# The last turns of a decoder's first token stage, written out in another order

**Trace summary.** How to read it: one execution, slowest core, us unless ns; L and a number is a source line. 1 busy time by engine, 2 the same in 40 slices (tenths; PEclk the granted TensorE clock), 3 DMA queues, 4 the chain that set the end, 5 groups by cost and what they waited for, 6 DMA issues and landing times.

```text
span 1037.9 us, 14162 instructions
## 1 busy us (share of the span) xinstructions
PE 984.7 (95%) x4804; PEld 608.5 (59%) x4820; DVE 612.8 (59%) x1760; ACT 534.4 (51%) x1348; POOL 209.7 (20%) x371
## 2 busy tenths in 40 slices
PE   7999999999999999997899999999998789989997
PEld 4444444444444444442677777777775466867885
DVE  2557454566455555454444888888886434456776
ACT  1555555555555555554354666675765222344552
POOL 0300000000000000010123343434432111125664
PEclk9999999999999999998999999999999989999999
DMA  9210100001013100001210112102001040101100
GB/s 331 95 37 21 36 21 18 24 21 36 21 36 82 36 21 21 1 21 62 85 51 15 38 51 72 51 1 72 1 12 51 0 147 21 46 31 37 41 31 31
DMA packets 25307, 47.40 MB, mean 46 GB/s; under 512 B 2301, under 2 KB 15764, under 8 KB 24340
## 3 DMA queue, kind: packets, MB, share of 16 engines
q1 hardware_dynamic: 25236, 46.50, 13.5%
HBM read 31.80 MB, written 14.68 MB: 45 GB/s over the span
## 4 chain that ended last, share of the span: by engine, by line
PE 46%; DVE 3%; ACT 1%; POOL 1%; issue 1%; POOLq 0%
PE t_ps_c L1192 7%; PE t_ps_w L1172 5%; PE t_ps_a L1147 5%; PE t_ps_o L1771 3%; PE t_ps_s L1753 3%; PE a_ps_s L689 3%; PE a_ps_o L710 3%; PE t_ps_w L1180 2%; PE t_ps_f L1788 2%; PE t_ps_x L1243 1%; PE t_ps_c L1227 1%; PE t_ps_h L1211 1%; PE a_ps_t L701 1%; PE t_ps_s L1761 1%; PE t_ps_h L1137 1%
## 5 line engine op out<-in xcount | busy, mean ns | idle before, releaser
L555 DVE CUSTOM_DVE_ANT_0 a_probs<-a_ps_s,a_hide 128x1024 f32<-128x1024 f32 (+7 forms) x256 | 183.8, 755 | 206.9 <-PE a_ps_s L437 206.9
L513 ACT ACTIVATE a_probs<-a_probs,a_negmax 128x1024 f32<-128x1024 f32 (+7 forms) x256 | 196.2, 768 | 212.6 <-DVE a_negmax L555 212.6
L437 PE MATMUL a_ps_s<-a_q_t,a_k_t 64*128 64x512 f32 (+3 forms) x768 | 160.5, 522 | 10.1 <-DVE a_negmax L555 10.1
L453 PE MATMUL a_ps_o<-a_probs,a_v_s 128*64 128x512 f32 (+3 forms) x768 | 140.3, 501 | 1.4 <-DVE a_v_s L567 1.2
L415 PE MATMUL a_ps_p<-a_xt,a_w 128*128 128x512 f32 x256 | 124.8, 621 | 7.4 <-DMA a_xt<-in_xt 6.4
L437 PEld LDWEIGHTS a_ps_s<-a_q_t,a_k_t 64*128 64x128 f32 x768 | 61.6, 187 | 83.1 <-issue 39.7
L453 PEld LDWEIGHTS a_ps_o<-a_probs,a_v_s 128*64 128x64 f32 x768 | 48.7, 137 | 85.3 <-issue 77.0
L415 PEld LDWEIGHTS a_ps_p<-a_xt,a_w 128*128 128x128 f32 x256 | 45.8, 193 | 82.6 <-issue 73.8
L153 POOL MEMSET x_vbd<- 128x6592 f32 x1 | 5.6, 5597 | 425.5 <-DVE a_v L546 425.5
L422 PEld LDWEIGHTS a_ps_p<-a_w,a_xt 128*128 128x128 f32 x512 | 60.8, 192 | 19.4 <-issue 19.4
L1172 PE MATMUL t_ps_w<-k_wk,t_nt 128*128 128x390 f32 (+1 forms) x192 | 70.6, 517 | 1.4 <-ACT t_nt L1328 1.3
(11 more groups left out here) (222 smaller groups left out, 1492.6 us busy)
## 6 DMA issues: line engine op xcount, KB each, us to landing
d_heads<-a_out SPq DMA_DIRECT2D x16, 512.0 KB, 2.8
t_heads<-d_heads SPq DMA_DIRECT2D x8, 1024.0 KB, 5.4
a_w<-in_a_w SPq DMA_DIRECT2D x8, 384.0 KB, 3.8
x_wkv<-in_w_t SPq DMA_DIRECT2D x2, 1024.0 KB, 11.9
t_xb<-in_x SPq DMA_DIRECT2D x8, 256.0 KB, 5.6
d_x<-t_x SPq DMA_DIRECT2D x4, 512.0 KB, 6.8
a_xb<-d_x SPq DMA_DIRECT2D x2, 1024.0 KB, 8.5
d_x<-a_x SPq DMA_DIRECT2D x16, 128.0 KB, 1.7
```

Of the source, the lines that this page charges most:

```text
L437: mm = pe.matmul(ps_s[:, h, lo:hi], k_t[rows, m % 2, q0:q0 + P], q_t[rows, m % 2, lo:hi], start=True, stop=True)
L453: mm = pe.matmul(ps_o[rows, lo:hi], v_s[:, j % PB, rows], probs[:, j % PB, h, lo:hi], start=j == 0, stop=last)
L513: nc.scalar.activation(probs[:, j % PB, h, kt * P:S], probs[:, j % PB, h, kt * P:S], ACT.Exp, bias=negmax[:, m % 2, j, h:h + 1], scale=-1. ...
L555: nc.vector.tensor_tensor_reduce(probs[:, j % PB, h, q0:S], ps_s[:, h, q0:S], hide[:, 0:S - q0], -1.0, 3.4e38, ALU.add, ALU.min, negmax[:, ...
```

**Old kernel.**

| | before |
|---|---|
| time, median of 3 runs | 1037.0 us (1036.07 to 1038.57) |
| the profiled execution: its time, its span | 1039.72 us, 1037.9 us |
| TensorE (PE) busy in the span | 984.7 us, 95% |
| VectorE, ScalarE, GpSimd busy | 612.8, 534.4, 209.7 us |
| PE busy in 790 to 800, 800 to 810, 810 to 820, 820 to 830 us | 8.67, 9.97, 6.75, 6.08 us |
| granted clock in the same stretches | 1.00, 1.00, 0.93, 0.84 |
| PE busy and granted clock, 830 to 850 us | 15.71 us, 0.77 |
| PE busy and granted clock, 850 to 870 us | 20.00 us, 1.00 |

**Computes.**

```python
x = _layernorm(x + _L0_attn_ref(x, ...))                # self attention, 16 heads, softmax over queries
x = _layernorm(x + _L0_xattn_ref(x, ctx_768, mask, ...))# 77 context keys + 1 null key, 16 heads
x = _layernorm(x + _L0_ffn_ref(x, w1, w2))              # bitlinear(gelu(bitlinear(x)))
x = _layernorm(x + _L1_attn_ref(x, ...))                # causal, one head of 256
x = _layernorm(x + _L1_xattn_ref(x, ctx_768, ...))
x = _layernorm(x + _L1_ffn_ref(x, ...))

def _quant_act(x):
    scale = 127.0 / clip(max(abs(x), axis=-1), EPS)
    return clip(round(x * scale), -128.0, 127.0) / scale

def _bitlinear(x, w):
    return einsum('bsi,oi->bso', _quant_act(x), _quant_weight(w))
```

**Modification.** The pipeline's loop ends with turn NT, and what followed is written out by hand on each engine. On TensorE the weighing of tile 15 comes straight after turn 16, in which tile 14 is weighed; it writes to the first bank of `ps_w` in place of `ps_c` (`cross`). The four projections are spread between the steps of tiles 13 to 15, the first score comes after tile 14's feed-forward, and the second one after tile 15's feed-forward. The waits on banks follow: the feed-forward of tiles 14 and 15 waits for the residual of the tile ahead, the third projection for the norm that reads the borrowed bank. VectorE, ScalarE and GpSimd get lists in the matching order.

```diff
--- before.py
+++ after.py
@@ -1039,6 +1039,9 @@
         vw, vw_out = t_.sem("t0_vw"), t_.sem("t0_vw_out")
         x3_st = t_.sem("t0_x3_st")
 
+        def cross(n):
+            return ps_c[:, 0:D] if n < NT - 1 else ps_w[:, 0, 0:D]
+
         def pieces():
 
             for i, (h, n) in enumerate(GROUPS):
@@ -1049,7 +1052,7 @@
             return (n - N_KV) % NP0, DC - 1 - (n - N_KV) // NP0
 
         def turns(turn):
-            for u in range(NT + FORWARD):
+            for u in range(NT + 1):
                 def at(step, lag, *more):
                     if 0 <= u - lag < NT:
                         step(u - lag, (u - lag) % G, *more)
@@ -1184,12 +1187,12 @@
                 pe.wait_ge(pt_out, n * NW + NW)
                 if n == 0:
                     pe.wait_ge(by_a, count[N - 1])
-                if n > 0:
+                if 0 < n < NT - 1:
                     pe.wait_ge(normed[CN], n)
-                if n >= FORWARD - WEIGH:
+                if FORWARD - WEIGH <= n < NT - 1:
                     pe.wait_ge(res3, n - 1)
                 for i, (c, w) in enumerate(BLK):
-                    mm = pe.matmul(ps_c[:, 0:D], pt[0:w, t % 2, i, :], keep.vw0[0:w, n // (NT // B), i, :],
+                    mm = pe.matmul(cross(n), pt[0:w, t % 2, i, :], keep.vw0[0:w, n // (NT // B), i, :],
                                    start=i == 0, stop=i == len(BLK) - 1)
                 mm.then_inc(o_s, 1)
 
@@ -1222,7 +1225,9 @@
 
             def feed_forward(n, t):
                 pe.wait_ge(hqt_out, n + 1)
-                pe.wait_ge(normed[CN], min(n + 2, NT))
+                pe.wait_ge(normed[CN], min(n + 2, NT - 1))
+                if n >= NT - 2:
+                    pe.wait_ge(res3, n)
                 for i in range(HID // P):
                     mm = pe.matmul(ps_c[:, 0:D], hqt[:, t % 2, i * P:(i + 1) * P], keep.w2q[:, i, :],
                                    start=i == 0, stop=i == HID // P - 1)
@@ -1233,6 +1238,8 @@
                     pe.wait_ge(ones, 2)
                 pe.wait_ge(normed[X3N], n + 1)
                 pe.wait_ge(xqt_out, min(n + 2, NT))
+                if n == NT - 1:
+                    pe.wait_ge(vw_out, n)
                 for e in range(DC):
                     mm = pe.transpose(ps_x[:, e * P:(e + 1) * P], x3[:, t, 3 + e * P:3 + (e + 1) * P], ident[:])
                 mm.then_inc(x3t, 1)
@@ -1248,15 +1255,6 @@
                     fold(n)
 
             def turn(at, u):
-                if u == NT + 1:
-                    pe.wait_ge(pt_out, NT * NW)
-                    pe.wait_ge(xnt_out, NT)
-                    nxt.project(pe, 0)
-                    nxt.project(pe, 1)
-                if u == NT + 2:
-                    nxt.score(pe, 0)
-                if u == NT + 3:
-                    nxt.score(pe, 1)
                 at(turn_hidden, FORWARD)
                 at(scores, SCORE)
                 at(out_projection, 0, 0)
@@ -1272,18 +1270,43 @@
                 if u == 2:
                     fold_all(N_VW + len(BLK), N)
                 at(hidden, HIDDEN)
-                if u == NT + 1:
-                    nxt.project(pe, 2)
                 at(turn_probs, SCORE)
                 at(turn_x3, FORWARD)
                 at(weigh, WEIGH)
                 if u > 0:
                     at(turn_queries, 0)
-                if u == NT + 1:
-                    nxt.project(pe, 3)
                 at(values, FORWARD)
 
+            def last(step, n, *more):
+                step(n, n % G, *more)
+
             turns(turn)
+            last(weigh, 15)
+            last(turn_hidden, 13)
+            pe.wait_ge(pt_out, NT * NW)
+            pe.wait_ge(xnt_out, NT)
+            nxt.project(pe, 0)
+            last(turn_x2, 14)
+            last(feed_forward, 13)
+            last(hidden, 14)
+            last(turn_x3, 13)
+            nxt.project(pe, 1)
+            last(values, 13)
+            pe.wait_ge(normed[CN], NT)
+            nxt.project(pe, 2)
+            last(turn_hidden, 14)
+            nxt.project(pe, 3)
+            last(turn_x2, 15)
+            last(hidden, 15)
+            last(feed_forward, 14)
+            nxt.score(pe, 0)
+            last(turn_x3, 14)
+            last(values, 14)
+            last(turn_hidden, 15)
+            last(feed_forward, 15)
+            nxt.score(pe, 1)
+            last(turn_x3, 15)
+            last(values, 15)
             pe.wait_ge(res3, NT)
             pe.wait_ge(vw_out, NT)
             pe.wait_ge(hqt_out, NT)
@@ -1374,8 +1397,6 @@
 
             def turn(at, u):
                 at(turned_hidden, FORWARD)
-                if u == NT + 3:
-                    nxt.exponential(act, 0)
                 at(exponentials, SCORE)
                 if u == 0:
                     take(0, N_VW - NP0)
@@ -1385,21 +1406,36 @@
                     take(N_VW + len(BLK), N)
                 at(turned_x2, HIDDEN)
                 at(hidden_values, HIDDEN)
-                if u == NT + 1:
-                    nxt.take_q(act, 0)
-                    nxt.take_q(act, 1)
                 at(turned_x3, FORWARD)
                 at(turned_probs, SCORE)
                 at(turned_queries, 0)
                 if u == 0:
                     take(N_VW - NP0, N_VW + 3)
-                if u == NT + 1:
-                    nxt.take_q(act, 2)
-                    nxt.take_q(act, 3)
                 at(values_out, FORWARD)
 
             null_values()
+            def last(step, n, *more):
+                step(n, n % G, *more)
+
             turns(turn)
+            last(turned_hidden, 13)
+            last(turned_x2, 14)
+            nxt.take_q(act, 0)
+            last(hidden_values, 14)
+            last(turned_x3, 13)
+            nxt.take_q(act, 1)
+            last(values_out, 13)
+            nxt.take_q(act, 2)
+            last(turned_hidden, 14)
+            nxt.take_q(act, 3)
+            last(turned_x2, 15)
+            last(hidden_values, 15)
+            last(turned_x3, 14)
+            last(values_out, 14)
+            last(turned_hidden, 15)
+            nxt.exponential(act, 0)
+            last(turned_x3, 15)
+            last(values_out, 15)
             nxt.exponential(act, 1)
             for n in range(NT - 4):
                 nxt.scalar(act, n)
@@ -1480,11 +1516,11 @@
 
             def cross_stats(n, t):
                 dve.wait_ge(o_s, n + 1)
-                norm_stats(CN, n, t, ps_c[:, 0:D])
+                norm_stats(CN, n, t, cross(n))
 
             def cross_norm(n, t):
                 dve.wait_ge(var[CN], n + 1)
-                nc.vector.scalar_tensor_tensor(cn[:], ps_c[:, 0:D], mv[:, CN, t, 0:1], keep.rows[:, 1, :],
+                nc.vector.scalar_tensor_tensor(cn[:], cross(n), mv[:, CN, t, 0:1], keep.rows[:, 1, :],
                                                ALU.subtract, ALU.mult).then_inc(normed[CN], 1)
 
             def residual_2(n, t):
@@ -1574,11 +1610,33 @@
                 at(cross_norm, WEIGH)
                 at(residual_2, WEIGH)
                 at(x2_stats, WEIGH)
-                if u == NT + 2:
-                    nxt.masked(dve, 0)
+
+            def last(step, n, *more):
+                step(n, n % G, *more)
 
             null_keys()
             turns(turn)
+            last(x2_of, 14)
+            last(quantise_x2, 14)
+            last(cross_stats, 15)
+            last(cross_norm, 15)
+            last(residual_2, 15)
+            last(x2_stats, 15)
+            last(residual_3, 13)
+            last(x2_of, 15)
+            last(hidden_max, 14)
+            last(x3_of, 13)
+            last(round_hidden, 14)
+            last(quantise_hidden, 14)
+            last(quantise_x2, 15)
+            last(residual_3, 14)
+            last(hidden_max, 15)
+            last(x3_of, 14)
+            last(round_hidden, 15)
+            last(quantise_hidden, 15)
+            nxt.masked(dve, 0)
+            last(residual_3, 15)
+            last(x3_of, 15)
             nxt.masked(dve, 1)
             for n in range(NT - 4):
                 nxt.vector(dve, n)
@@ -1617,7 +1675,14 @@
             nc.gpsimd.memset(nrm[:, :, D - 1:D], 1.0).then_inc(ones, 1)
             nc.gpsimd.memset(x3[:, :, 3:4], 1.0).then_inc(ones, 1)
             nc.gpsimd.memset(nxt.hide[:, 0:S - P], 0.0).then_inc(nxt.zeros, 1)
+            def last(step, n, *more):
+                step(n, n % G, *more)
+
             turns(turn)
+            last(rstd_of, 15, CN)
+            last(rstd_of, 15, X2N)
+            for n in (13, 14, 15):
+                last(rstd_of, n, X3N)
             pool.wait_ge(o_s, NT)
             folding.clear_operands()
             for n in range(NT - 3):
```

**Outcome.** The kernel now needs 0.53% less time.

The changed kernel took 1033.78 us (median of 10 runs, 1028.54 to 1035.93) against 1038.97 us for the kernel before, timed beside it (10 runs, 1036.07 to 1041.84): a ratio of 0.9947, 95% interval 0.9927 to 0.9966, or 5.5 us less (3.5 to 7.6; the medians are 5.2 us apart). The profiled executions have spans of 1037.9 and 1031.1 us; TensorE was busy 984.7 and 983.7 us of them.

A forecast was written before the change was run, and what follows sets the result against it. Bound by tile 15's chain to its turned x3 in the first stage's drain, where TensorE waits in order: 1.5 + 3.2 = 4.7 us, less 1 us for clock, about 3.7 us gained; 1033.3 us, range 1030.0 to 1036.2.

The forecast's parts named there:

- the earlier weighing of tile 15: In the first stage's drain: weighing about 9 us earlier, mostly not kept; quantised hidden layer turned at 819.7 us, gaining 1.5 us.
- the later second score: At tile 15's hidden layer: its turn no longer waits for the next stage's second score, gaining 3.2 us.
- The clock term: At the new TensorE gap at tile 13: may bring a low-clock stretch to a projection; 1 us taken off the gain.
- The path to slower: Behind the new gap: three projections and a score at half speed add 5.6 + 3.8 us, giving 1041.7 us; slower 0.07.
- The last norm: Tile 15's last norm on VectorE: 3.95 us beside GpSimd's clears, ending when they do, expected to stay.

**Why the prediction was right.**

Forecast was a gain of 3.7 us: 1.5 us from the earlier weighing of tile 15 and 3.2 us from the later second score, less 1 us for TensorE's clock. Measured were 5.5 us (3.5 to 7.6). That the predicted 1033.3 us lies so close to the measured 1033.78 us is luck in part: the gain was sized too small, and the kernel before came out at 1038.97 us in the longer series and not at 1037.0.

The traces are compared in the drain, in which the first stage runs out: from the start of tile 12's values to the start of the second turn of the next stage's attention probabilities. That took 49.54 us before and 43.54 us after, 6.0 us less.

- **The main cause is the place of the next stage's second score**, as the forecast said. Before, it stood ahead of the turn of tile 15's quantised hidden layer, which was ready 3.25 us before TensorE turned it (821.17 to 824.42 us), and tile 15 ends the stage. After, the score fills the gap in which TensorE waits for tile 15's last norm anyway (6.14 us before, 3.13 after). With the score put back early in the changed kernel the time was 1036.84 us, 0.9991 of before (95% interval 0.9974 to 1.0008): 3.85 of the 6.0 us are lost, and the gap is 6.14 us again. The score moved late alone, in the kernel before, gave 1034.11 us, 0.9963 of before (0.9943 to 0.9982), and 2.7 us in the drain.
- **The early weighing and the order around it are worth less, but not little.** The score's place is worth 2.7 us of the drain in the old order and 3.85 in the new one; the order is worth 2.15 us with the score early in both kernels and 3.3 us with it late in both (46.84 against 43.54 us). Timed, the order alone gave 0.9 us, within the interval of none, and the score's place alone 3.8 us. Tile 15 is weighed some 9 us earlier, and its hidden layer is ready 2.6 us earlier (1.9 were forecast); the rest is lost, as forecast, since projections and VectorE's list lie between, and TensorE waits 2.78 us for tile 13's x3 (3 were estimated). With the score put back, the changed order kept 2.3 us at the turn of the hidden layer; 1.6 us of these are value products and a score that no longer run at the low clock (1.13 and 3.17 us for 2.07 and 3.81). The adjacent weighing was not tried alone.
- **The clock term had the wrong sign.** One microsecond was taken off for a stretch at the low clock (0.50, 1.2 GHz) behind the new gap in which TensorE waits for tile 13's x3. In the trace after, that gap (2.78 us) brought none, and the shorter gap at the end brought a gain: 0.25 us on x3's turn and 0.94 us on the value products, less 0.5 us on the third score (3.42 for 2.92), so 0.7 us more instead of 1 us less. The worry was not empty: with GpSimd's clears delayed, in another kernel with the same order up to there, the same gap of 2.78 us did cost 1.7 us.
- **The path to slower**, three projections and a score at half speed behind that gap, did not come: in the trace after, the projections took 1.88 to 1.94 us and the score 3.60.
- **The clock alone is not the cause, but a share.** With the old order and repeated products in the gaps, the low stretch ahead of tile 15's hidden layer was gone and that layer turned 1.53 us earlier, of the 5.3 us that the change gained there; at the second turn of probabilities 0.73 us was left of it. That kernel took 1036.87 us, 0.9976 of before (0.9959 to 0.9993).
- **The last norm did stay at 3.95 us**, as forecast, and it was GpSimd's clears: with these made to wait for the norm, it took 0.41 us and the kernel 1028.07 us, 0.9896 of before. The page "SBUF — State Buffer" of the Trainium skill (Who interferes with whom) says that VectorE and GpSimd share a port pair that one of them holds for a whole instruction, and that a tensor_scalar on VectorE can be one that needs it; the traces agree, 3.95 us beside the clears and 0.41 without.

Left open: the timed ratios have intervals of about 2 us to either side, so the split of 6.0 us is that of single traces. And how much of the timed 5.5 us is the clock stays open. Of the 29 executions of the kernel before, those with a mean granted clock of 0.990 over the whole execution took 1034.78 to 1036.16 us, and those with 0.983 took 1040.69 to 1043.14 us. At 0.988 the changed kernel took 1033.13 to 1035.93 us (5 executions) and the kernel before 1036.68 to 1038.04 us (6): 2.6 us between the medians, with the rest going along with a higher mean clock. In the two profiled executions (0.985 and 0.989) the low stretches of the drain alone are enough for that difference; where they lay in the others, no trace shows.

**What to carry to other kernels.**

When a stage drains into the next, look for the tile that ends it and for what stands ahead of its steps in an in-order list; work of the next stage belongs behind the last step that the chain needs, into the wait that is there in any case. Do not count such a move by the wait alone: what used to fill one gap leaves another, and the products that follow may pay for it in clock, or get it back. And read the odd long instruction on the chain (3.95 us where its like take 0.41): one added wait on the engine beside it took another 3.2 us from the drain, and the ratio of times from 0.9947 to 0.9896.

**What the runs showed of the hardware.**

- The same TensorE gap of 2.78 us, behind the same work, was followed by full clock in one execution (projection 1.88 us, 0.44 us for the turn) and by a low stretch in another (projection 2.84 us, value products 1.80). What decided it no run shows; a forecast for one such gap is a chance, here of 1.7 us.
- More products can take less time: repeated scores in two gaps made the kernel 0.9976 of before (0.9959 to 0.9993).
- VectorE's norm, begun 0.09 us after GpSimd's clears, was held through both of them, 1.12 and 2.83 us: it took 3.95 us in five kernels, and 0.41 us where the clears were made to wait for it. The masked maximum of the scores, which reads one operand from PSUM, took 1.09 us beside the clears and 1.07 without.
